# A five-layer tower on one core: grouping of the attention scores by row halves, order of the token mixing, place of the setup

### Which function is being tuned?

```python
h = einsum('bhid,oi,od->bho', x, weighted_sum, weight)     # token mixing, x is (8, 512, 256, 4)
h = layernorm(h + ((h@w_q) @ (h@w_k).T * 16) @ (h@w_v))    # attention without softmax
h = layernorm(h + sigmoid(xr@W_r.T) * (square(relu(xk@W_k.T)) @ W_v.T))   # xr, xk mix h with its shift
h = layernorm(h + scan(a_t, gx_t))                         # a_t = exp(-8*softplus(cap)*sigmoid(h@Wr.T+br))
# last layer: softmax attention (16 heads of 16, rotary), then a top-2-of-8 mixture of experts
q, k = rope(h@Wq+bq), rope(h@Wk+bk)
x1 = layernorm(h + softmax(q@k.T / 4) @ v @ Wo + bo)
out = layernorm(x1 + moe(x1))                              # FF = 1024, 8 experts, 2 for each token
```

### What was edited?

Three things. Stages n and n+1 of "max", and of "exp", now have one time (`n // 2 / 8` instead of `n / 16`), so that the order is exp n, exp n+1, max n, max n+1 (n even), and nothing of another kind lies between these four. The token mixing transposes x in contiguous pieces of 128 columns, in the order of the input (i, d), instead of picking every fourth column; the mixing weights are built to match, by VectorE (an outer product) and 16 transposes. And the setup becomes stages of the order: x is loaded behind only two small loads, the weight transposes, `at16`, the large memsets and the small `cap` work are placed between the mixing stages of the first batch, and each consumer waits for what it needs.

```diff
-                timed += [(at + g + n / 16 + 0.001, ("max", b, g, n)), (at + g + 2 + n / 16, ("exp", b, g, n))]
+                timed += [(at + g + n // 2 / 8 + 0.001, ("max", b, g, n)), (at + g + 2 + n // 2 / 8, ("exp", b, g, n))]
...
+START = tuple(("wc", u, -13.0) for u in range(4)) + tuple(("wT", m, -12.2 + 0.25 * m) for m in range(len(MATS))) + (
+    ("fill", -11.6), ("at16", -9.6), ("cap0", -9.0), ("cap1", -8.6))
+    for stage in START:
+        timed.append((stage[-1], (stage[0], 0) + stage[1:-1]))
...  (SyncE: the loads)
-                for dst, src in LOADS:
-                    sp.dma_start(dst, src).then_inc(w_loaded, 16)
-            for m in range(2):
-                load_x(m)
+                sp.dma_start(wsn, rows(a["L0_tok_weighted_sum"])).then_inc(ws_loaded, 16)
+                sp.dma_start(tokw[:], rows(a["L0_tok_weight"])).then_inc(ws_loaded, 16)
+                for m in range(2):
+                    load_x(m)
+                for dst, src in MAT_LOADS:
+                    sp.dma_start(dst, src).then_inc(mats_loaded, 16)
+                for dst, src in LOADS:
+                    sp.dma_start(dst, src).then_inc(rest_loaded, 16)
...  (TensorE)
-            pe.wait_ge(w_loaded, 16 * N_LOADS)
-            for m in MATS:                      # 8 matrices, 4 transposes each
...
-            pe.wait_ge(dve_setup, 3)
+                if kind == "wc":
+                    pe.wait_ge(spread_ready, 1)
+                    g = room(pe, key)
+                    for k in range(2):
+                        for c in range(KC):
+                            k0 = (2 * key[2] + k) * P
+                            ins = tr(g[:, k * D + c * P:k * D + (c + 1) * P], spread[c][:, k0:k0 + P], ident[:])
+                    ins.then_inc(fill_sem(key), 1)
+                elif kind == "wT":
+                    if key[2] == 0:
+                        pe.wait_ge(mats_loaded, 16 * len(MATS))
...                     # 4 transposes, as before, for each of 7 matrices
-                    xv = xin[:, m % 2].rearrange("p (c q d) -> p d c q", c=2, d=DP)
                     for k in range(DP):
-                        kk = DP * u + k
-                        ins = tr(g[:, k * P:(k + 1) * P], xv[:, kk // 2, kk % 2, :], ident[:])
+                        k0 = (DP * u + k) * P
+                        ins = tr(g[:, k * P:(k + 1) * P], xin[:, m % 2, k0:k0 + P], ident[:])
...  (VectorE)
-            for k in range(2 * DP):
-                link(v.tensor_tensor(wc[:, k, :], wT0[:, mat("ws"), k % 2, :], wb[:, :, k // 2], ALU.mult))
+            dve.wait_ge(ws_loaded, 32)
+            for c in range(KC):
+                ins = v.tensor_tensor(spread[c].rearrange("p (i d) -> p i d", d=DP), wsn[:, c, :].unsqueeze(2).to_broadcast([P, D, DP]),
+                                      tokw[:, c, :].unsqueeze(1).to_broadcast([P, D, DP]), ALU.mult)
+            ins.then_inc(spread_ready, 1)
```

More of the change, by code:

```diff
@@ L25 @@
 EPS = 1e-5
-N_LOADS = 28
 WRING = 3
@@ L38 @@
 ROW_MAX = PARTS * HD
-SETUP_MATS = 3
-MATS = ("ws", "wq", "wk", "fr", "fk", "fv", "ai", "ar")
+SETUP_MATS = 2
+MATS = ("wq", "wk", "fr", "fk", "fv", "ai", "ar")
 BANKS = 8
@@ L43 @@
 NO_BANK = ("ln", "nrm", "xr", "xk", "res", "at", "cap", "sq", "gx0", "gx1", "gx2", "sin", "cos", "stack", "h3in",
-           "bo", "sme", "top", "scat")
+           "bo", "sme", "top", "scat", "fill", "cap0", "cap1")
 MIXING = -12.4
+START = tuple(("wc", u, -13.0) for u in range(4)) + tuple(("wT", m, -12.2 + 0.25 * m) for m in range(len(MATS))) + (
+    ("fill", -11.6), ("at16", -9.6), ("cap0", -9.0), ("cap1", -8.6))
 FIRST = (("hT0", 0, -8.00), ("hT0", 1, -7.94), ("g", -7.80), ("gv", -7.62), ("bm", -7.46), ("y", 0, -7.30),
@@ L84, in schedule @@
             timed.append((at + g + 3 + 0.42, ("avT", b, g)))
+    for stage in START:
+        timed.append((stage[-1], (stage[0], 0) + stage[1:-1]))
     timed.sort(key=lambda item: item[0])
     return [key for _, key in timed]
-SETUP = [("wT", m) for m in MATS] + [("at16",)]
 def place(order):
@@ L128, in tower @@
         ORDER = schedule()
-        plan = place(SETUP + ORDER)
+        plan = place(ORDER)
         LN_AT = {key[1:]: n for n, key in enumerate(key for key in ORDER if key[0] == "ln")}
@@ L210, in tower @@
         ncols = sbuf(p1, "ncols", [P, 2, KC])
+        tokw = sbuf(p1, "tokw", [P, KC, DP])
         hcols = sbuf(p1, "hcols", [P, KC])
@@ L255, in flat @@
             return ap.rearrange("p a n -> p (a n)")
-        wnat = probs[:].rearrange("p b c n -> p (b c n)").rearrange("p (m c n) -> p m c n", m=len(MATS), c=KC)
-        wb = flat(s[0][:]).rearrange("p (o d) -> p o d", d=DP)
+        wnat = probs[:].rearrange("p b c n -> p (b c n)").rearrange("p (m c n) -> p m c n", m=len(MATS) + 1, c=KC)
+        wsn = wnat[:, len(MATS)]
+        spread = [flat(s[c][:]) for c in range(KC)]
         wT0 = flat(w12[0][:])[:, 0:SETUP_MATS * KC * D].rearrange("p (m c n) -> p m c n", m=SETUP_MATS, c=KC)
@@ L268, in tower @@
         turned = [[w3[q][:], ka[q]] for q in NQ2]
-        w_loaded = sem("weights_loaded")
-        pool_setup, dve_setup, act_setup = sem("pool_setup"), sem("dve_setup"), sem("act_setup")
-        dve_own, act_own, pool_own = sem("dve_own"), sem("act_own"), sem("pool_own")
+        ws_loaded, mats_loaded, rest_loaded = sem("ws_loaded"), sem("mats_loaded"), sem("rest_loaded")
+        pool_setup, spread_ready = sem("pool_setup"), sem("spread_ready")
+        cap_in, cap_log, caps_ready = sem("cap_in"), sem("cap_log"), sem("caps_ready")
+        dve_own, pool_own = sem("dve_own"), sem("pool_own")
         x_loaded, x_used = sems("x_loaded"), sem("x_used")
@@ L287, in tower @@
         table_ready, blank_ready, padded = sem("steps_ready"), sem("blank_ready"), sem("padded")
-        blanked = sem("blanked")
+        blanked, stacks_filled = sem("blanked"), sem("stacks_filled")
         attention_done, biases_loaded, w2_loaded = sem("attention_done"), sem("biases_loaded"), sem("w2_loaded")
@@ L306, in bcast @@
             return ap.rearrange("(o n) -> o n", o=1).broadcast_to([P, n])
[L308 to L313, removed]
+        MAT_LOADS = [(wnat[:, n], rows(a[name])) for n, name in enumerate((
+            "L0_attn_w_q", "L0_attn_w_k", "L0_ffn_W_r", "L0_ffn_W_k", "L0_ffn_W_v", "L1_attn_Wi", "L1_attn_Wr"))]
+        LOADS = [(wv0[:], rows(a["L0_attn_w_v"])), (wqk[:, :, 0:D], rows(a["L1_ffn_Wq"])),
                   (wqk[:, :, D:2 * D], rows(a["L1_ffn_Wk"])), (wv1[:], rows(a["L1_ffn_Wv"])),
@@ L329, in _ @@
         def _(sp):
-            with nc.allow_non_contiguous_dma(reason="columns and broadcasts of small weights, once"):
-                for dst, src in LOADS:
-                    sp.dma_start(dst, src).then_inc(w_loaded, 16)
             def load_x(m):
                 sp.dma_start(xin[:, m % 2, :], x_src[m]).then_inc(x_loaded[m % 2], 16)
-            for m in range(2):
-                load_x(m)
+            with nc.allow_non_contiguous_dma(reason="columns and broadcasts of small weights, once"):
+                sp.dma_start(wsn, rows(a["L0_tok_weighted_sum"])).then_inc(ws_loaded, 16)
[6 more added lines that the diff above has]
+                    sp.dma_start(dst, src).then_inc(rest_loaded, 16)
             def load_stack(b, g):
+                if (b, g) == (0, 0):
+                    sp.wait_ge(stacks_filled, 1)
                 if g == 0:
@@ L408, in _ @@
             pe.wait_ge(pool_setup, 2)
-            pe.wait_ge(w_loaded, 16 * N_LOADS)
-            for m in MATS:
[L411 to L423, removed]
-            pe.wait_ge(dve_setup, 3)
             def to_channels(key, src):
@@ L461, in _ @@
                 hTq = hT[q][:, :, 1:T + 1]
-                if kind == "max":
+                if kind == "wc":
[9 more added lines that the diff above has]
+                        pe.wait_ge(mats_loaded, 16 * len(MATS))
+                    g = room(pe, key).rearrange("p (c n) -> p c n", c=KC)
+                    for kc in range(KC):
+                        for c in range(KC):
+                            ins = tr(g[:, kc, c * P:(c + 1) * P], wnat[:, key[2], c, kc * P:(kc + 1) * P], ident[:])
+                    ins.then_inc(fill_sem(key), 1)
+                elif kind == "at16":
+                    for m in range(SETUP_MATS):
+                        copied(pe, ("wT", 0, m))
+                    g = room(pe, key)
+                    for kc in range(KC):
+                        for dc in range(KC):
+                            ins = mm(g[:, kc * D:(kc + 1) * D], wT0[:, mat("wk"), dc, kc * P:(kc + 1) * P],
+                                     wT0[:, mat("wq"), dc, :], start=dc == 0, stop=dc == KC - 1)
+                    ins.then_inc(fill_sem(key), 1)
+                elif kind == "max":
                     g, n = key[2:]
@@ L523, in _ @@
                     m = b * TT + key[2]
+                    if m == 0:
+                        for u in range(4):
+                            copied(pe, ("wc", 0, u))
```

(50 more changed lines are left out.)

### What did one profiled run look like?

One profiled execution on the slowest core, in us unless ns is written; L12 is line 12 of the kernel. 1 busy time (PEld: TensorE's weight loads), 2 busy tenths in 40 slices (PEclk: granted clock), 3 DMA queues, 4 the chain that ended last, 5 costly groups with the idle time before them and its releaser, 6 DMA issues. The chain is left out here.

```text
span 2053.8 us, 27834 instructions
## 1 busy us (share of the span) xinstructions
PE 1733.7 (84%) x8664; PEld 1168.1 (57%) x8665; DVE 875.6 (43%) x2072; ACT 832.8 (41%) x1767; POOL 372.0 (18%) x346
## 2 busy tenths in 40 slices
PE   4778888998998999999898899962999999999910
PEld 3656644554554545545444343422999999999900
DVE  4124374555565564665666566622011111111158
ACT  1343436545446445445445444440433333333302
POOL 1011111101300300211311201031122222222233
PEclk9989999987988999899888776785999999999955
DMA  5102321121221221121121222126666666666553
GB/s 160 52 21 84 76 69 50 51 79 47 76 68 57 67 76 58 59 64 48 57 66 40 63 85 65 38 93 240 183 183 186 184 183 183 180 180 180 133 155 101
DMA packets 113869, 207.45 MB, mean 101 GB/s; under 512 B 16976, under 2 KB 65360, under 8 KB 113776
## 3 DMA queue, kind: packets, MB, share of 16 engines
q1 hardware_dynamic: 97312, 177.21, 27.4%
q0 software_dynamic: 16464, 29.08, 7.0%
HBM read 155.11 MB, written 50.59 MB: 100 GB/s over the span
## 5 line engine op out<-in xcount | busy, mean ns | idle before, releaser
L767 DVE TENSOR_REDUCE mx<-ps 128x1 f32<-128x512 f32 x512 | 342.4, 687 | 281.8 <-PE ps L468 272.2
L642 ACT ACTIVATE probs<-ps 128x512 f32<-128x512 f32 x512 | 293.2, 595 | 297.6 <-PE ps L476 285.3
L1117 PEld LDWEIGHTS ps<-xTe,w 128*128 128x128 f32 x2304 | 270.6, 193 | 5.4 <-issue 1.8
L1117 PE MATMUL ps<-xTe,w 128*128 128x128 f32 x2304 | 271.2, 276 | 1.2 <-ACT xTe L1141 1.2
L476 PE MATMUL ps<-qst,kst 64*128 64x512 f32 x512 | 227.3, 559 | 49.8 <-ACT probs L642 48.7
L1127 PE MATMUL ps<-w,heT 128*128 x1152 | 260.5, 379 | 0.0
L468 PE MATMUL ps<-kst,qst 64*128 64x512 f32 x512 | 202.5, 466 | 51.7 <-DVE mx L767 50.5
L1170 DVE TENSOR_TENSOR ye<-ps,b 128x256 f32<-128x256 f32 x72 | 30.6, 424 | 480.8 <-PE ps L1127 474.5
L476 PEld LDWEIGHTS ps<-qst,kst 64*128 64x128 f32 x512 | 84.7, 205 | 259.0 <-issue 180.5
L1127 PEld LDWEIGHTS ps<-w,heT 128*128 128x128 f32 x1152 | 213.3, 190 | 26.2
L1189 POOL DMA_INDIRECT x_all<-ye,xrow x72 | 112.2, 1559 | 435.0 <-DVE ye L1173 419.8
(11 more groups left out here) (213 smaller groups left out, 2032.4 us busy)
## 6 DMA issues: line engine op xcount, KB each, us to landing
w<-in_L_ffn_W_dram SPq DMA_DIRECT2D x72, 1024.0 KB, 5.7
xin<-in_x_dram SPq DMA_DIRECT2D x32, 512.0 KB, 3.6
qst<-qk_parts SPq DMA_DIRECT2D x192, 64.0 KB
kst<-qk_parts SPq DMA_DIRECT2D x192, 64.0 KB
xrow<-xs SPq DMA_DIRECT2D x72, 136.0 KB, 4.3
qk_parts<-qkhi SPq DMA_DIRECT2D x32, 256.0 KB, 2.1
qk_parts<-qklo SPq DMA_DIRECT2D x32, 256.0 KB, 2.1
w<-in_L_ffn_W_dram POOLq DMA_DIRECT2D x8, 1024.0 KB, 13.7
```

The lines of the kernel that those rows point to most:

```text
L642: fn(probs[:, n // 4 % 2, n % 4, :], full(act, key), ACT.Exp, scale=HD ** -0.5).then_inc(drain_sem(key), 1)
L767: v.tensor_reduce(mx[:, g % 2, qt, head:head + 1], full(dve, key), AX_X, ALU.max).then_inc(drain_sem(key), 1)
L1117: ins = mm(pH[j][:, f, :], w1[:, r % WRING, kc, f * P:(f + 1) * P], xTe[j][:, kc, :], start=kc == 0, stop=kc == KC - 1)
```

### How fast was the old version?

| | |
|---|---|
| device time, median of 3 | 2040.61 us |
| time of the profiled execution | 2055.54 us, its span 2053.8 us |
| PE busy, whole span | 1733.7 us (84%) |
| DVE busy, ACT busy | 875.6 us (43%), 832.8 us (41%) |
| 240 to 1280 us: PE busy | 945.6 of 1040 us, granted clock 0.96, 0.88, 0.84, 0.74 in 240-400, 400-800, 800-1200, 1200-1280 |
| 240 to 1280 us: DVE, ACT busy | 612.1, 502.5 us |
| 1420 to 1950 us (experts): PE busy | 518.5 of 530 us, granted clock 0.98 |
| VectorE, one row-maximum reduction 128x512 | 687 ns, x512 |
| ScalarE, one exponential 128x512 | 595 ns, x512 |
| first instruction of the order on PE | at 35.34 us |

### What did the forecast say?

The prediction took TensorE to bound the pipeline of batches. From 2040 us it subtracted 70 for the scores (100 less 30 for waits and clock) and 18 for the start: 1952 us, 8 times in 10 between 1895 and 2005.

### What happened to the run time?

The kernel now needs 4.9% less time.

The changed kernel takes 1941.87 us (median of 4 runs, 1939.98 to 1942.62), the kernel before 2044.4 us on the same chip (4 runs): ratio 0.9506, 95% interval 0.9451 to 0.956, 102.5 us less. The profiled execution took 1942.62 us, its span is 1940.8 us, 113 us shorter than that of the kernel before; that one was profiled in an execution of 2055.54 us, 11 us above its median, so what the traces add up to is some 10 us more than the difference of the medians.

What follows compares the result with a forecast made beforehand.

Steps and rivals of the forecast that it cites:

- TensorE bounds the stretch of the batches, and VectorE and ScalarE have room: Between 240 and 1280 us TensorE is busy 91% of the time, VectorE and ScalarE below 60%.
- Matmuls of different row halves overlap, so a group of four costs 0.66 us instead of twice 0.66: Score matmuls: each of 256 quartets should cost 0.66 us; with other work between its two steps it cost 1.32.
- 100 us less of TensorE's time: Scores: 256 quartets x 0.6 (other work lay between in six of ten) x 0.66 us saved.
- 30 us off for waits and for a clock that falls a little: Scores: 30 us deducted for growing waits on two PSUM banks of each kind and a slightly lower clock.
- The net term: Scores: 100 us less of TensorE's time, with 30 us taken off for waits and clock, gives 70 us gained.
- Of 23 us at the start I count 18: Start: x transposes begin at 12 instead of 35.34 us; late x tiles and weight work moved into mixing leave 18.
- The contiguous transposes have no term: Token mixing: contiguous transposes of x may give some us more, but nothing was counted for them.
- The forecast of 88 us gained: Whole kernel: 70 us from the scores and 18 from the start, taken off 2040 us.
- engine term: Scores: 100 us less of TensorE's time, before the 30 us taken off for waits and clock.
- start term: Start of the kernel: 18 us counted of the 23 us by which the x transposes begin earlier.

### Why was the prediction right, and which of its steps missed?

The prediction was 1952 us, 8 times in 10 between 1895 and 2005; measured were 1941.87 us. The main cause of the gain is the new order of the scores: with it alone put back the kernel took 2043.8 us, 102 us more. Of that, about 40 us are time of TensorE saved by matmuls of two row halves running side by side; the larger part, about 56 us in the profiled executions, came because TensorE spent less time at its low clock (334.5 us of the stretch with the old order, 221.9 with the new one). In what follows a pair is one exp and one max matmul, a group is four of them side by side, and the stretch runs from the first transposes of h to the last transposes of the softmax attention.

**TensorE bounds the stretch of the batches, and VectorE and ScalarE have room: right.** TensorE stayed busy 87% of the stretch (1039.3 of 1200.2 us), VectorE and ScalarE 58% and 50%, and waits of score matmuls fell from 101.5 to 86.4 us.

**Matmuls of different row halves overlap, so a group of four costs 0.66 us instead of twice 0.66: right.** 175 groups stand alone after the change, and those at the full clock take 0.67 us. Two experiments separate what is in it. Lone pairs put into two halves, with the old order, take 0.43 instead of 0.66 us and the kernel 1975.8 us: with overlap alone the ratio to the kernel before is 0.964, with neither overlap nor grouping 0.9955, a gain of 64 us (the two ran on different chips; the medians differ by 68). Groups kept together but put into one half take 1.13 us and the kernel 2002.6 us: grouping alone gains 41 us, although it gives up the overlap that 70 adjacent groups had before. So the 0.65 us saved for two lone pairs are 0.46 by overlap (1.13 - 0.67) and 0.19 by grouping (2 x 0.66 - 1.13), which I put down to fewer changes between 64-row and 128-row matmuls; no run changes their number alone. The Trainium skill (TensorEngine Tiling (Array Packing), Key Properties) says that different tiles of the array can load weights and multiply in parallel and that a change of tiling mode drains TensorE. The traces agree with the first (0.43 against 0.66 us) and fit the second: no weights are loaded for 0.33 us ahead of and 0.36 us behind a lone pair of the kernel before (medians of 195).

In the whole kernel the two do different things. If each us at the low clock is counted as half (the work in it would take half at the full clock, waits would not), the stretch takes 1129.0 us with neither, 1125.6 with grouping alone, 1088.5 with overlap alone and 1089.3 with both. Overlap carries all of the saving of engine time that can be seen; what grouping adds to it inside a group is lost again where two groups meet, as eight matmuls take 2.65 us there and four lone pairs in two halves take 4 x 0.43. The 41 us of grouping alone, and the some 30 us that it gains on top of overlap (ratios 0.964 and 0.951 to the kernel before), are nearly all clock.

**"100 us less of TensorE's time": too large.** The estimate was that six of ten groups save 0.66 us. Counted as above, score time fell from 349.7 to 306.9 us, 43 us. Two things made it smaller. Only 234 pairs of 512 stood alone before, fewer than five of ten. And in 35 places two groups follow one another with nothing between; these eight matmuls take 2.65 us, as much as four lone pairs before, because the second group waits until VectorE and ScalarE have emptied the banks.

**"30 us off for waits and for a clock that falls a little": wrong in sign, and the larger miss.** The granted clock of the stretch rose from 0.87 to 0.91; the time at 1.2 GHz fell from 351.6 to 221.9 us. Counted as above this is 65 of the 106 us that the stretch became shorter. It is no chance of one execution: mean clocks over the whole span are 0.900 to 0.902 in four runs of the change and 0.873 to 0.881 in ten runs with the order put back. That it pays is seen in the rest of the work, which the order doesn't touch: it went from 884.5 to 850.4 us, but with the low clock counted as half it stayed (780.4 and 782.4 us). The net term was forecast at 70 us, and 102 came back when the order was put back.

**"Of 23 us at the start I count 18": missed.** The first transposes of x were forecast 23 us earlier, at 12 us, and 18 of these us were to reach the end. The first transposes of h came only 6.4 us earlier. The start of the x transposes was nearly as forecast (9.96 us), but the large memsets, moved between the copies of transposed weights, held VectorE's queue and with it TensorE for 11.8 us. With these memsets moved behind the mixing the kernel took 1930.9 us, 11 us less. With the order put back and all else kept the kernel gained 10 us on the one before (ratio 0.9955).

**The contiguous transposes have no term: right for the time.** With the strided read put back the kernel took 1941.65 us, no more than the change. A block of four such transposes takes 0.78 instead of 0.75 us, so about 2 us of engine time were saved by estimate; by the count above it could be up to 9, hidden behind a clock that was a little higher with the stride.

The forecast of 88 us gained lay close to the measured 102 in part by luck: an engine term 57 us too large and a start term 12 us too large made up for a clock whose gain was taken for a loss.

What stays open is why the clock recovers sooner. Both kernels fall to the low level mostly behind idle time of TensorE (two of the falls before had none in the 7 us ahead), about equally often in the stretch (32 times before, 28 after), but a stay at 1.2 GHz lasts 11.0 us on average before and 7.9 after. One such fall in each, first the 7 us ahead of it and then the stay; before:

```profile
1221.00:1228.00 7.00, 5.18 (x28) 2.34 (x28) 6.75 (x14) 3.47 (x7) 1.24 (x2) 1.00 0.43 128
1228.00:1269.00 41.00, 38.59 (x129) 15.89 (x128) 22.42 (x74) 14.46 (x27) 10.12 (x9) 0.50 0.21 66
```

and after:

```profile
1215.20:1222.20 7.00, 3.41 (x20) 0.98 (x16) 6.53 (x25) 3.36 (x7) 2.35 (x1) 0.97 0.23 76
1222.20:1239.30 17.10, 14.82 (x50) 5.30 (x50) 7.14 (x32) 6.79 (x13) 7.76 (x8) 0.51 0.20 68
```

TensorE is idle for 1.8 and 3.6 of the 7 us ahead, then busy nearly all of the time at half speed, 41 and 17 us long. Time at the low clock fell with each half of the change (334.5 us with neither, 279.9 with grouping, 307.2 with overlap alone, 221.9 with both, one profiled execution each), and the clocks over the whole span of all their runs fit (0.873 to 0.881, 0.889 to 0.895, 0.881 to 0.891, 0.900 to 0.902). Which property of the order does it, no run shows.

### What carries over to other kernels?

Matmuls with K of 64 should meet a partner in the other row half, side by side in one group, and behind them the other work in long pieces: here that took 5% off a kernel of which only a fifth was such matmuls. Groups that follow one another directly give the saving back while they wait for their banks, so other work belongs between them. Count the clock with the term: in this kernel, bound by TensorE, the denser order shortened the stays at the low clock, and that gave more than the engine time saved. When setup moves into a pipeline, look at what stands in front of the copies that free PSUM banks; memsets there, from 21.07 to 32.50 us, cost 11 us of the whole.

### What did the runs show of the hardware?

- A 64x512 exp and max pair takes 0.66 us in one row half and 0.43 us in two; four take 1.13 us in one half and 0.67 us in two, whether the program's order is exp, exp, max, max or exp, max, exp, max. In the kernel before a lone pair took 0.66 us at the full clock and 1.15 us at the low one (medians of 195 and 26).
- With exp n, max n (one half), exp n+1, max n+1 (the other half) as the program's order, the trace shows both exp matmuls starting first in 124 of 175 groups, so a matmul can start ahead of one that stands before it in the program when they lie in different row halves.
- A weight load of 128x128 float32 took 212 ns when it picked every fourth column and 141 ns when contiguous. The Trainium skill (SBUF — State Buffer, Door 1: The DMA port swizzle) says that SBUF reads fastest while several accesses fall into one 16-byte line; every fourth float32 falls into a new one, so the trace agrees in direction.
